# Copying scaled probabilities by DMA into an fp32r tile before their transposes, and writing values from the bank to their padded places

## The diff under test

GpSimd still writes the scaled probabilities to `probs`. A DMA on the SyncE queue then copies each unit in two halves of 512 KB, from SBUF to SBUF, into the new tile `probs_r` of type fp32r. That tile holds one unit, so the copy of a half waits until the transposes of the same half of the unit before are done. The transposes read `probs_r` and an fp32r identity. ScalarE writes the values from the bank to `v_pad` in one instruction. To make room, `v_new` and a quarter of `c_few` go to other tiles, and the first loads of `x_res` wait until the small projections are done.

```diff
+        ident_r = sb("ident_r", [P, P], fp32r)
+        probs_r = sb("probs_r", [P, UH, T], fp32r)
-        v_new = sb("v_new", [P, NB, C])
...
+            def move(g, u, half):
+                n = g * NU + u
+                at = half * UH // 2
+                if half == 0:
+                    sp.wait_ge(scaled, n + 1)
+                after(sp, tr_filled, NCH * (n - 1) + NCH // 2 * (half + 1))
+                sp.dma_start(probs_r[:, at:at + UH // 2, :].bitcast(fp32), probs[:, u * UH + at:u * UH + at + UH // 2, :])\
+                  .then_inc(moved[half], 16)
             def body(g):
+                if not (isinstance(g, int) and g == 0):
+                    move(g - 1, 4, 0)
+                    move(g - 1, 4, 1)
                 if live(g + 1, G):
                     load_c(g + 1)
                     load_small(g + 1)
-                for s in range(3):
-                    finish(g - 1, s)
+                move(g, 0, 0)
+                move(g, 0, 1)
+                finish(g - 1, 0)
+                move(g, 1, 0)
+                move(g, 1, 1)
+                finish(g - 1, 1)
+                move(g, 2, 0)
+                move(g, 2, 1)
+                finish(g - 1, 2)
                 if live(g + 2, G):
                     load_x(g + 2)
+                move(g, 3, 0)
                 finish(g - 1, 3)
+                move(g, 3, 1)
...
-                    after(act, v_spread, (g - 1) * NB + i + 1)
-                    act.activation(v_new[:, i, :], ps[:, P - CT:3 * P], ACT.Copy).then_inc(job_emptied, 1)
+                    after(act, pv_filled, (g - 1) * NB + i + 1)
+                    dst = v_pad[:, i, :, :].rearrange("p (a e) (f d) -> p a (e f) d", e=2, f=2)
+                    act.activation(dst[:, :, 0:4:3, :], ps[:, P - CT:3 * P].rearrange("p (a e d) -> p a e d", e=2, d=D),
+                                   ACT.Copy).then_inc(job_emptied, 1)
...
-            def spread(g, i):
...
-                pe.wait_ge(scaled, gg * NU + u + 1)
+                pe.wait_ge(moved[q // 2], (gg * NU + u + 1) * 16)
                 for k in range(QH):
-                    last = pe.transpose(ring_ps[at % 2][:, k * S:(k + 1) * S], probs[:, u * UH + q * QH + k, :], ident[:, :])
+                    last = pe.transpose(ring_ps[at % 2][:, k * S:(k + 1) * S].bitcast(fp32r), probs_r[:, q * QH + k, :],
+                                        ident_r[:, :])
                 last.then_inc(tr_filled, 1)
...
-                pe.wait_ge(v_spread, gg * NB + s + 1)
+                pe.wait_ge(job_emptied, job_count(gg, ("v", s)))
```

More of the change, by code:

```diff
@@ L125, in xattn_kernel @@
         small = sb("small", [P, MKV, NB, NSM])
-        c_few = sb("c_few", [P, CK, NB * B])
+        c_few = sb("c_few", [P, CK - 1, NB * B])
         ident = sb("ident", [P, P])
+        ident_r = sb("ident_r", [P, P], fp32r)
         parity = sb("parity", [P, 2])
@@ L148, in xattn_kernel @@
         few_a = probs_flat[:, at_small + n_small:at_small + n_small + 2 * NB * B].rearrange("p (k n) -> p k n", k=2)
+        few_last = x_res[:, :, :].rearrange("p i c -> p (i c)")[:, 0:NB * B]
         few_b = vT[:, 1:3, :, :].rearrange("p k b t -> p k (b t)")
@@ L151, in xattn_kernel @@
             .rearrange("p (g m b t) -> p g m b t", g=G, m=MKV, b=NB)
-        wq_raw = v_new[:, 0:3, :]
+        wq_raw = pT[:, :, :].rearrange("p h s -> p (h s)")[:, G * MKV * NB * NSM:G * MKV * NB * NSM + 3 * C]\
+            .rearrange("p (k c) -> p k c", k=3)
         wo_raw = y_all[:, 0:3 * C].rearrange("p (k c) -> p k c", k=3)
@@ L172, in xattn_kernel @@
         ident_made = sem("ident_made")
+        ident_r_made = sem("ident_r_made")
         parity_made = sem("parity_made")
@@ L191, in xattn_kernel @@
         job_emptied = sem("job_emptied")
-        v_spread = sem("v_spread")
+        moved = [sem(f"moved{i}") for i in range(2)]
         res_loaded = [sem(f"res_loaded{i}") for i in range(2)]
@@ L288, in _ @@
             sp.dma_start(w_q2[0:CT, 2, :], wq[2 * P:C, 2 * P:C]).then_inc(w_q2_loaded, 16)
-            sp.dma_start(c_few[:, :, :], cT_small[0]).then_inc(c_few_loaded, 16)
+            sp.dma_start(c_few[:, :, :], cT_small[0][:, 0:CK - 1, :]).then_inc(c_few_loaded, 16)
+            sp.dma_start(few_last, cT_small[0][:, CK - 1, :]).then_inc(c_few_loaded, 16)
             for i in range(len(SMALL)):
@@ L305, in _ @@
             sp.dma_start(wo_raw[CT:CT + 1, 2, :], bo.rearrange("(a c) -> a c", a=1)).then_inc(w_o_loaded, 16)
+            sp.wait_ge(small_freed, N_SMALL)
             for i in range(2):
                 load_res(i, i)
-            sp.wait_ge(small_freed, N_SMALL)
             sp.dma_start(small_scr[1], small_all[:, 1, :, :, :].rearrange("p m b t -> p (m b t)")).then_inc(small_stored, 16)
@@ L328, in _ @@
                 body(g)
+            for half in range(2):
+                move(G - 1, 4, half)
             for s in range(NB):
@@ L396, in slot @@
             def slot(g, n):
+                if isinstance(g, int) and (g, n) == (0, 1):
+                    pool.wait_ge(job_filled, job_count(0, ("kv", MKV - 1)))
+                    pool.wait_ge(w0_lo_made, MKV)
+                    pool.memset(v_flat, 0.0).then_inc(v_pad_cleared, 1)
                 if live(g, G):
@@ L406, in slot @@
                 if n == 1:
[L407 to L411, removed]
                     if live(g + 1, G):
@@ L434, in evacuate @@
                 if kind == "v":
-                    after(act, v_spread, (g - 1) * NB + i + 1)
-                    act.activation(v_new[:, i, :], ps[:, P - CT:3 * P], ACT.Copy).then_inc(job_emptied, 1)
+                    if isinstance(g, int) and (g, i) == (0, 0):
+                        act.wait_ge(v_pad_cleared, 1)
+                    after(act, pv_filled, (g - 1) * NB + i + 1)
+                    dst = v_pad[:, i, :, :].rearrange("p (a e) (f d) -> p a (e f) d", e=2, f=2)
+                    act.activation(dst[:, :, 0:4:3, :], ps[:, P - CT:3 * P].rearrange("p (a e d) -> p a e d", e=2, d=D),
+                                   ACT.Copy).then_inc(job_emptied, 1)
                 elif kind == "q":
@@ L531, in _ @@
             act.wait_ge(parity_made, 2)
+            act.activation(ident_r[:, :], ident[:, :], ACT.Copy).then_inc(ident_r_made, 1)
             for i in range(3):
@@ L589, in slot @@
                     copy_pT(g, n, 0)
-                    if live(g, G):
-                        spread(g, 0)
                     copy_pT(g, n, 1)
-                    if live(g, G):
-                        spread(g, 1)
                     if live(g + 1, G):
@@ L606, in slot @@
                     copy_pT(g, n, 0)
-                    if live(g, G):
-                        spread(g, 2)
-                        spread(g, 3)
                     if live(g + 1, G):
@@ L744, in small_jobs @@
             def small_jobs(m):
-                pe.wait_ge(c_few_loaded, 16 * 3)
+                pe.wait_ge(c_few_loaded, 16 * 4)
                 pe.wait_ge(w_few_loaded[0], 16 * len(SMALL))
@@ L754, in small_jobs @@
                     for k in range(CK):
-                        few = c_few[:, k, :] if i == 0 else few_a[:, k, :] if k < 2 else few_b[:, k - 2, :]
+                        few = (c_few[:, k, :] if k < CK - 1 else few_last) if i == 0 else few_a[:, k, :] if k < 2 else few_b[:, k - 2, :]
                         last = pe.matmul(ring_ps[n % 2][:, :], w_small[:, i, k, m * P:(m + 1) * P], few,
@@ L936, in _ @@
             pe.wait_ge(ident_made, 1)
+            pe.wait_ge(ident_r_made, 1)
             small_jobs(0)
```

## What the kernel has to compute

```python
B, S, C, CA, HEADS, HD = 128, 128, 320, 512, 20, 16
segments = [(0, 77), (77, 81), (81, 85), (85, 128)]     # own to_k, to_v in each
q = heads(x @ to_q_w)
out = sum(merge(softmax(q @ heads(ctx[:, a:e] @ to_k[s]).T / sqrt(HD)) @ heads(ctx[:, a:e] @ to_v[s]))
          for s, (a, e) in enumerate(segments))
out = out @ to_out_w + to_out_b + x
```

## Where the time went without the edit

| | before |
|---|---|
| median time of 3 runs | 1647.81 us (1647.1 to 1649.69) |
| profiled execution, its time and span | 1649.84 us, span 1648.0 us |
| TensorE matmul (PE) busy | 1595.8 us, 97% |
| VectorE (DVE) busy | 1287.1 us, 78% |
| ScalarE (ACT) busy | 1176.9 us, 71% |
| GpSimd (POOL) busy | 981.7 us, 60% |
| transposes of probabilities, L896 | 2560 of 128x128, 377.9 us busy |
| share of TensorE in the chain that ended last | 84% |
| hardware DMA queue | 20.5% of 16 engines' span |
| granted TensorE clock | 0.997 |

### Its profile

One profiled execution on the slowest core, in us unless ns is written; L12 is line 12 of the kernel. 1 busy time (PEld: TensorE's weight loads), 2 busy tenths in 40 slices (PEclk: granted clock), 3 DMA queues, 4 the chain that ended last, 5 costly groups with the idle time before them and its releaser, 6 DMA issues.

```text
span 1648.0 us, 44427 instructions
## 1 busy us (share of the span) xinstructions
PE 1595.8 (97%) x16248; PEld 1398.2 (85%) x16248; DVE 1287.1 (78%) x1744; ACT 1176.9 (71%) x2053; POOL 981.7 (60%) x779
## 2 busy tenths in 40 slices
PE   5999999999999999999999999999999999999996
PEld 2578888888888888888888888888888888888885
DVE  1488888788887888878888788877888788887884
ACT  1277777777777777777777777777777777777775
POOL 1357665656665656665655665565766565666554
PEclk9999999999999999999999999999999999999999
DMA  7032112112212212212212212212211221221201
GB/s 274 9 101 80 61 60 71 63 58 78 70 51 76 73 43 78 70 55 74 70 43 78 78 52 70 70 50 71 78 69 53 70 71 50 78 70 52 80 25 49
DMA packets 60368, 114.51 MB, mean 69 GB/s; under 512 B 6257, under 2 KB 51762, under 8 KB 56114
## 3 DMA queue, kind: packets, MB, share of 16 engines
q1 hardware_dynamic: 60338, 114.09, 20.5%
HBM read 90.56 MB, written 23.51 MB: 69 GB/s over the span
## 4 chain that ended last, share of the span: by engine, by line
PE 84%; ACT 9%; issue 3%; SPq 1%; DMA 1%; DVE 1%; ACTq 0%; POOL 0%; DVEq 0%
PE job_ps L799 17%; PE ring_ps L896 16%; PE job_ps L777 12%; PE s_ps L861 10%; PE ring_ps L928 8%; PE job_ps L830 6%; PE ring_ps L913 5%; PE job_ps L816 3%; ACT pT L493 2%; ACT k_T L453 2%; PE job_ps L846 2%; PE ring_ps L756 2%; PE job_ps L833 2%; PE job_ps L802 1%; ACT k_T L446 1%
## 5 line engine op out<-in xcount | busy, mean ns | idle before, releaser
L368 POOL TENSOR_TENSOR probs<-probs,rl 128x1232 f32<-128x1232 f32 x320 | 578.6, 1832 | 231.9 <-DVE rl L685 231.9
L642 DVE TENSOR_REDUCE m_seg<-s_ps 128x16 f32<-128x1232 f32 x320 | 355.7, 1154 | 260.3 <-PE s_ps L861 260.3
L493 ACT ACTIVATE pT<-ring_ps 128x512 f32<-128x512 f32 x640 | 376.0, 598 | 200.1 <-PE ring_ps L896 195.7
L896 PE MATMUL ring_ps<-ident,probs 128*128 128x128 f32 x2560 | 377.9, 276 | 24.5 <-ACT oT_raw L504 13.3
L656 DVE TENSOR_TENSOR probs<-s_ps,m_seg 128x1232 f32<-128x1232 f32 x320 | 353.7, 1147 | 0.0
L674 DVE TENSOR_REDUCE l_seg<-probs 128x16 f32<-128x1232 f32 x320 | 352.2, 1142 | 0.3 <-ACT probs L477 0.3
L896 PEld LDWEIGHTS ring_ps<-ident,probs 128*128 128x128 f32 x2560 | 304.5, 145 | 56.0 <-ACT oT_raw L504 22.1
L477 ACT ACTIVATE probs<-probs 128x2048 f32<-128x2048 f32 x160 | 306.1, 1913 | 7.0 <-DVE probs L660 7.0
L799 PE MATMUL job_ps<-c,w 128*128 128x312 f32 x1860 | 306.6, 314 | 0.0
L799 PEld LDWEIGHTS job_ps<-c,w 128*128 128x128 f32 x1860 | 269.1, 188 | 20.6 <-issue 20.6
L378 POOL TENSOR_TENSOR oT<-oT_raw,oT 128x384 fp32r<-128x384 f32 x128 | 128.0, 1012 | 180.4 <-ACT oT L512 180.3
(11 more groups left out here) (65 smaller groups left out, 1594.8 us busy)
## 6 DMA issues: line engine op xcount, KB each, us to landing
c_in<-in_cT SPq DMA_DIRECT2D x32, 1024.0 KB, 5.1
x_raw<-in_xT SPq DMA_DIRECT2D x32, 768.0 KB, 4.3
x_res<-in_x SPq DMA_DIRECT2D x128, 160.0 KB, 2.2
out<-y_all SPq DMA_DIRECT2D x128, 160.0 KB, 1.8
small<-small_scratch SPq DMA_DIRECT2D x31, 80.0 KB, 4.8
small_scratch<-pT SPq DMA_DIRECT2D x1, 2400.0 KB, 10.4
c_few<-in_cT_small SPq DMA_DIRECT2D x1, 1024.0 KB, 8.4
probs<-in_L_xattn_to_k_object_w SPq DMA_DIRECT2D x1, 640.0 KB, 8.9
```

Of the source, the lines that this page charges most:

```text
L368: pool.tensor_tensor(pr[:, :, a:e], pr[:, :, a:e], r[:, :, s:s + 1].broadcast_to((P, UH, e - a)), ALU.mult)
L493: act.activation(pT[:, h:h + QH, :], ring[:, :].rearrange("p (h s) -> p h s", h=QH), ACT.Copy)\
L642: dve.tensor_reduce(m_seg[:, :, k:k + 1], s_heads[:, :, a:e], axis=AX.X, op=ALU.max).then_inc(max_reduced, 1)
L896: last = pe.transpose(ring_ps[at % 2][:, k * S:(k + 1) * S], probs[:, u * UH + q * QH + k, :], ident[:, :])
```

## Measured

New time over old: 0.9854, so faster.

The kernel after takes 1622.92 us (median of 4 runs, 1622.33 to 1628.91) against 1648.24 us before: 25.3 us less, a ratio of 0.9854 with a 95% interval of 0.983 to 0.9879. It is faster, but by less than a third of the 88 us that were forecast.

The account below looks back on a forecast made before the run. TensorE, busy 97% of the span, was taken to bound the kernel. From 1648 us, 125 came off for faster transposes, 30 were added for waits on ScalarE and 7 for copies: about 1560 us, range 1505 to 1645.

Parts of the forecast that it names:

- the first step of the mechanism: TensorE's probability transposes: in fp32r 60 to 90 ns instead of about 118, saving 115 to 128 us over 2560 transposes.
- VectorE can follow: VectorE waits 260.3 us for the scores, 1.6 us per unit, only about 0.8 us of it asked for.
- Some is given back where quarters wait for ScalarE: Transposed quarters now wait for ScalarE to empty the ring, which gives back 30 us of the gain.
- The copies mostly cause no wait: Each 512 KB half lands in about 3.5 us, tightest gap 4.4 us after the change; 5 to 10 us with the tail.
- The removed spreads only relieve ScalarE: Dropping the instructions that spread the values only relieves ScalarE; no time was put on it.
- The strongest way to the other side: fp32r transpose no faster, copies 1 us late once per 32 groups plus tail: about 1690 us; chance of slower 0.16.

## Afterwards

### Why the prediction was partly right

The forecast was 1560 us within 1505 to 1645, by a sum of 1648 - 125 + 30 + 7; measured were 1623 us. The direction and the first step of the mechanism hold: TensorE was the limit (97% busy), and a cheaper fp32r transpose shortened the kernel. The size failed: 25 us were gained and 88 forecast.

The main cause of the measured outcome is that an fp32r transpose steps by 86 ns where the fp32 one stepped by 109, a gain of 23 ns on each of 2560. That is 58 us at most, and not the 115 to 128 us of the forecast. **This is the term that was mis-sized**, and at both of its ends. The forecast read the fp32 step as 118 ns from four transposes that stood between other blocks; the median over the trace is 109, and this alone takes 23 us off the term. And it put the fp32r step at 70 to 75 ns, from the streaming of columns and the supposition that fp32r loads its weights "no slower"; measured are 86, and this takes the other 44 us. A kernel that runs TensorE alone confirms the price: 64 fp32r transposes in a row took 5.46 us, 85 ns each, and 64 fp32 ones 6.91 us, 108 each. On tiles with half the data columns, which are the weights of a transpose, the fp32r step fell to 60 ns; on tiles with half the moved columns and half the rows it stayed at 84. So the columns do stream faster in fp32r, and something that goes with the 128 columns of the data holds the step at 86 ns. The load of the weights is the likeliest, though no run shows it apart from the writing of the 128 output partitions, and in fp32 tiles with 128 such columns and half the rows stepped by 63. A row that was already read points the same way: two matmuls with only 32 moved columns still took 90 ns each. It is a weak measurement, two instructions in a mixture; ordinary fp32r matmuls of 64 columns with new weights stepped by 112 ns in a long row.

"VectorE can follow" was right: it waits 239.1 us for the scores after the change, 260.3 before.

"Some is given back where quarters wait for ScalarE", put at 30 us: right in kind, too large in size. A group gained 1.27 us where the shorter steps of its 80 transposes would give 1.81; 0.54 us are missing, 17 us over 32 groups. The clearest part is a wait of the output projection in the second of a group's five slots: ScalarE empties the bank of a query before it empties the ring that the projection needs. With the ring emptied first, on a kernel that also needs no copy for its first and last unit, a group went from 47.69 to 47.49 us and the kernel from 1613.1 to 1606.5 us, while the same order gave the kernel before nothing that the runs resolve (ratio 0.9995, 0.9986 to 1.0004). Another part may be that not all of the shorter step arrives between other matmuls: on TensorE alone, eight transposes among twenty matmul instructions saved 0.15 of 0.18 us. In the same slot a wait for VectorE's addition of the residual went from 3 times before to 32 times after (4.9 and 9.3 us in the waits view); no run removes it. The rest of the 0.54 us is open.

"The copies mostly cause no wait" was right for the middle of the kernel and too low for its ends. With the copy and no change of type a group took 49.07 us against 49.00, 2 us in all, but the kernel 15.6 us more. With the type as well, 19 waits for a copy in the groups came to 6.6 us, but without any copy a group was only 0.07 us shorter. The first transposes waited 7 us, since their copy stood in the queue behind a context load of 1024 KB and a store of 2400 KB, and the last ones 2.7 us. The forecast allowed 5 to 10 us with the tail and had not looked at the start. With the first and the last unit transposed without a copy 9 to 10 us came back. The forecast also had no term for the clock: after each of these two waits TensorE ran some us at half clock, and a longer stretch near the end, 13 us at a granted clock of 0.50, came ahead of the last waits for a copy and stayed when those were gone. The kernel before kept 1.00 there; what brings this stretch is open.

"The removed spreads only relieve ScalarE", the second ScalarE instruction that moved each batch's values, was right: with that part of the change alone the kernel took 0.9999 of the time before (0.9989 to 1.0008).

With measured sizes the terms are 1648 - 58 + 17 + 15 = 1622 us. The 17 and the 15 are what is missing inside the groups and outside them, so the sum must close; the 15 has a check of its own, the 13 us that the copy with fp32 transposes cost outside the groups. The strongest way to the other side, an fp32r transpose no faster than fp32, did not happen; with copies and fp32 transposes the kernel took 1665 us, against the 1690 put on it.

### What to carry to other kernels

Price an operation whose data are its weights by the larger of two steps, one that goes by the moved columns and one that goes by the weights' columns, each measured in the type in question; making one cheaper gives only the distance to the other (here 109 to 86 ns, where the moved columns alone would have allowed 60 or less). A step should be read over many instructions in a row, since four between other blocks read 118 ns here for 109. A copy that hides well in a steady loop still costs its latency at the first and the last turn, and more where large transfers stand ahead of it: 7.7 us instead of 2.9 for the first, and 9 to 10 us of the kernel's time for two units of 160. And when the bounding engine gets faster, look again at the order in which its neighbour empties its banks.

### What the runs showed of the hardware that was not expected

- An fp32 transpose of 128x64 data costs as much as one of 128x128 (109 ns); in fp32r it goes from 86 to 60 ns, so 128 columns can be moved in 60 ns. With 64x128 tiles it is the other way about: 63 ns in fp32 and 84 ns in fp32r. For such short tiles the plain type is the faster one.
- An ordinary fp32r matmul with new 128x128 weights steps by 112 ns at both 64 and 128 columns, 26 ns more than an fp32r transpose with as many weights; its weight load lasts 192 ns instead of 142 (medians). Why was not tested.
- SBUF to SBUF copies of 512 KB landed in 2.9 us (median of 320) with the queue at 47% of its engines' span, and slowed a group by 0.07 us.
